# Bias copies on ScalarE, another order in SyncE's opening queue, later constants issued by ScalarE

**Trace summary.** How to read it: one execution, slowest core, us unless ns; L and a number is a source line. 1 busy time by engine, 2 the same in 40 slices (tenths; PEclk the granted TensorE clock), 3 DMA queues, 4 the chain that set the end, 5 groups by cost and what they waited for, 6 DMA issues and landing times. The chain is left out here.

```text
span 717.8 us, 20945 instructions
## 1 busy us (share of the span) xinstructions
PE 611.3 (85%) x6874; PEld 400.6 (56%) x6874; DVE 500.9 (70%) x1349; ACT 399.4 (56%) x837; POOL 387.0 (54%) x680
## 2 busy tenths in 40 slices
PE   1168888999999999999999999987898899899910
PEld 0024455666666666666666666554566566677710
DVE  7266676888888888888888888737799973123740
ACT  0114566677777776776776677675444534533520
POOL 8003454565665565565665665654124666776234
PEclk9997999999999999999999999999999999999975
DMA  2343334333333333333233333100321223542411
GB/s 64 73 119 94 102 94 109 78 81 84 90 77 89 80 80 89 77 84 90 72 85 88 74 86 81 34 18 10 110 59 30 60 67 109 154 131 72 132 44 35
DMA packets 95639, 57.53 MB, mean 80 GB/s; under 512 B 20438, under 2 KB 86311, under 8 KB 95568
## 3 DMA queue, kind: packets, MB, share of 16 engines
q1 hardware_dynamic: 93672, 53.14, 28.6%
q0 software_dynamic: 1920, 3.79, 1.7%
HBM read 32.04 MB, written 25.07 MB: 80 GB/s over the span
## 5 line engine op out<-in xcount | busy, mean ns | idle before, releaser
L1841 POOL TENSOR_SCALAR_AFFINE_SELECT probs<-probs 128x256 f32<-128x256 f32 (+1 forms) x384 | 190.0, 500 | 182.9 <-ACT probs L1055 172.1
L1055 ACT ACTIVATE probs<-bank 128x512 f32<-128x512 f32 x384 | 215.5, 597 | 60.2 <-PE bank L746 60.0
L1315 DVE TENSOR_REDUCE row_max<-bank 128x2 f32<-128x512 f32 (+8 forms) x384 | 192.8, 550 | 42.5 <-PE bank L723 40.6
L746 PE MATMUL bank<-q_ring,KM 128*128 128x256 bf16 (+1 forms) x1024 | 143.6, 249 | 14.1 <-DMA q_ring<-shift_out 9.3
L746 PEld LDWEIGHTS bank<-q_ring,KM 128*128 128x128 bf16 x1024 | 70.3, 98 | 75.1 <-issue 35.2
L710 PE MATMUL bank<-KM,q_ring 128*32 128x512 bf16 (+6 forms) x1536 | 95.6, 336 | 12.5 <-DMA KM<-stacked_parts 7.2
L761 PE MATMUL bank<-probs,V 128*32 128x256 f32 x1024 | 81.2, 390 | 2.1 <-POOL probs L1841 2.1
L1068 ACT ACTIVATE KM<-bank,fb 128x512 f32<-128x512 f32 x64 | 43.4, 685 | 55.0 <-PE bank L815 53.5
L815 PE MATMUL bank<-x1T_all,fw 128*128 128x512 f32 x128 | 65.5, 635 | 0.4 <-ACT KM L1068 0.4
L884 PEld LDWEIGHTS bank<-fw,KM 128*128 128x128 f32 x512 | 60.6, 194 | 4.5 <-issue 4.1
L884 PE MATMUL bank<-fw,KM 128*128 128x128 f32 x512 | 62.2, 279 | 0.0
(11 more groups left out here) (184 smaller groups left out, 1008.0 us busy)
## 6 DMA issues: line engine op xcount, KB each, us to landing
stacked_parts<-parts SPq DMA_DIRECT2D x128, 64.0 KB, 2.1
KM<-stacked_parts SPq DMA_DIRECT2D x128, 48.0 KB
q_ring<-stacked_parts SPq DMA_DIRECT2D x96, 48.0 KB
x_in<-in_L_attn_x SPq DMA_DIRECT2D x32, 128.0 KB, 2.2
stacked_parts<-parts SPq DMA_DIRECT2D x32, 128.0 KB, 2.0
x_rows<-x SPq DMA_DIRECT2D x32, 128.0 KB, 1.9
x_in<-x_rows SPq DMA_DIRECT2D x16, 256.0 KB, 3.1
w<-in_L_ffn_W SPq DMA_DIRECT2D x16, 256.0 KB, 3.1
```

The costliest lines, as they stand in the source:

```text
L746: mm = pe.matmul(score_ps[i % 2][:, h * width:(h + 1) * width], KM[b.mod][:, first + h, j, kb * P:(kb + 1) * P], QS[b.mod][:, j, kb * P:T] ...
L1055: act.activation(probs[:, i, :], score_ps[i % 2][:, :], ACT.Exp, scale=SCALE).then_inc(p_sb, 1)
L1315: reduced = dve.tensor_reduce(row_max[:, s, g0:g0 + count], max_ring[u % 2][:, at:at + count * keys].rearrange("p (g k) -> p g k", k=keys) ...
L1841: pool.affine_select(out=diag, in_=diag, pattern=[[0, heads], [1, P]], compare_op=ALU.is_ge, fill=0.0, base=0, channel_multiplier=-1).then ...
```

**Starting point.**

| | before |
|---|---|
| median of three runs | 716.06 us (714.98 to 717.11) |
| the profiled execution's own time | 719.49 us |
| its span in the trace | 717.8 us |
| PE busy | 611.3 us (85%) |
| DVE busy | 500.9 us (70%) |
| ACT busy | 399.4 us (56%) |
| POOL busy | 387.0 us (54%) |
| mean granted clock of TensorE | 0.964 |

**Computes.**

```python
def _L0_attn_ref(x, Wq, bq, Wk, bk, Wv, bv, Wo, bo):
    def proj(W, b):
        y = jnp.einsum('bth,oh->bto', x, W) + b
        return y.reshape(B, T, nh, hs).transpose(0, 2, 1, 3)
    Q = _apply_rope(proj(Wq, bq), cos, sin)   # real = cos * even - sin * odd
    K = _apply_rope(proj(Wk, bk), cos, sin)
    V = proj(Wv, bv)
    scores = jnp.einsum('bhqd,bhkd->bhqk', Q, K) * (1.0 / jnp.sqrt(jnp.asarray(hs, x.dtype)))
    scores = jnp.where(causal, scores, jnp.asarray(-10000000000.0, x.dtype))
    y = jnp.einsum('bhqk,bhkd->bhqd', jax.nn.softmax(scores, axis=-1), V)
    return jnp.einsum('bth,oh->bto', y.transpose(0, 2, 1, 3).reshape(B, T, H), Wo) + bo
...
x = _layernorm(x + _L0_attn_ref(x, ...), axis=-1)
x = _layernorm(x + _L0_ffn_ref(x, ...), axis=-1)   # router, top 2 of 8 experts, capacity, fallback
```

**Modification.** ScalarE instead of VectorE does the eight bias copies, as soon as the first loads are in. SyncE's opening queue takes the weights, bias rows and the identity first, then the angle tables; the two bias transfers and the zeros of the spare rows stand ahead of the other constants; the three copies of KM's spare rows move into the first `read_stacks`. The fourteen loads for the expert part and the four writes of zeros go from the end of SyncE's steps 1 to 5 to the end of ScalarE's steps 1 to 6: six, four, five, one, one and one of them, where SyncE had two and then four in each step.

```diff
@@ -457,56 +457,38 @@
                 sp.dma_start(x_in[f.mod][:, :, :],
                              x_dram[bass.ds(f.n, 1)].rearrange("o p s d -> p (o s) d")).then_inc(x_in_dma[f.par], 16)

-            def moe_load(dst, name):
-                flat = dst[tuple(slice(None) for _ in dst.shape)]
-                if name == "token_no":
-                    flat = val_parts[:, 0:3, :].rearrange("p v k -> p (v k)")
-                elif len(dst.shape) == 3:
-                    flat = flat.rearrange("p a b -> p (a b)")
-                sp.dma_start(flat, consts[name]).then_inc(moe_in, 16)
-
-            def clear_rows(n):
-                rows = slice(n * CLEAR_ROWS * P, (n + 1) * CLEAR_ROWS * P)
-                sp.dma_start(y_dram[rows, :].rearrange("(p c) d -> p (c d)", p=P), zeros[:, :]).then_inc(y_zero, 16)
-
-            def later_loads(n):
-
-                if n == 1:
-                    sp.dma_start(fb2[:, :], ins["L0_ffn_fb2"].partition_broadcast(P)).then_inc(moe_in, 16)
-                    sp.dma_start(b2[:, :, :], ins["L0_ffn_b2"].partition_broadcast(P)).then_inc(moe_in, 16)
-                elif n < 6:
-                    for dst, name in moe_loads[n - 2::4]:
-                        moe_load(dst, name)
-                    clear_rows(n - 2)
-
             load_x(seq(0))
+            for half, name in enumerate(("even", "odd")):
+                sp.dma_start(heads_loaded[half], consts[f"wqk_{name}"]).then_inc(first_in, 16)
+                sp.dma_start(bias_rows[:, half, :], consts[f"b_{name}"].rearrange("p o -> o p")).then_inc(first_in, 16)
+            load([(ident, "ident")], first_in)
             for half, name in enumerate(("cos", "sin")):
                 angles = consts[name][0:2 * GROUPS * ROT].rearrange("x (o t) -> x o t", o=1)
                 sp.dma_start(table_dram[half].rearrange("(x j) t -> x j t", j=JT),
                              angles.to_broadcast([2 * GROUPS * ROT, JT, T])).then_inc(tables_out, 16)
-            load([(ident, "ident")], first_in)
-            for half, name in enumerate(("even", "odd")):
-                sp.dma_start(heads_loaded[half], consts[f"wqk_{name}"]).then_inc(first_in, 16)
-                sp.dma_start(bias_rows[:, half, :], consts[f"b_{name}"].rearrange("p o -> o p")).then_inc(first_in, 16)
             sp.wait_ge(tables_out, 32)
             for half, table in enumerate((cos, sin)):
                 sp.dma_start(table[:, :], table_dram[half]).then_inc(tables_in, 16)
-            load(const_loads, const_in)
             sp.wait_ge(bias_set, 8)
             for half, bias in enumerate((b_even, b_odd)):
                 sp.dma_start(bias[:, :], bias_rows[:, 2 + half, :].rearrange("o (p u) -> o p u", u=1)).then_inc(bias_in, 16)
+            sp.wait_ge(cleared, 3)
+            for i in range(2):
+                sp.dma_start(stack_dram[i, len(Q_PARTS):, 0, 0:JT * ROT, :],
+                             zeros_bf[0:SHIFT_ROWS * JT, 0:T]).then_inc(spare_rows, 16)
+            load(const_loads, const_in)
             for s in range(QB):
                 sp.dma_start(bv[:, s, :], consts["bv"].partition_broadcast(P)).then_inc(const_in, 16)
             sp.dma_start(bo[:, :], ins["L0_attn_bo"].partition_broadcast(P)).then_inc(const_in, 16)
-            sp.wait_ge(cleared, 7)
-            for i in range(2):
-                sp.dma_start(stack_dram[i, len(Q_PARTS):, 0, 0:JT * ROT, :],
-                             zeros_bf[0:SHIFT_ROWS * JT, 0:T]).then_inc(spare_rows, 16)
-            sp.wait_ge(km_cleared, RING)
-            sp.wait_ge(km_picks, 2)
-            for i in range(1, RING):
-                sp.dma_start(KM[i][USED_ROWS:SLOT, :, :, :].rearrange("p g j t -> p (g j t)"),
-                             KM[0][USED_ROWS:SLOT, :, :, :].rearrange("p g j t -> p (g j t)")).then_inc(km_rows_in, 16)
+
+            def spread_picks():
+
+                sp.wait_ge(cleared, 7)
+                sp.wait_ge(km_cleared, RING)
+                sp.wait_ge(km_picks, 2)
+                for i in range(1, RING):
+                    sp.dma_start(KM[i][USED_ROWS:SLOT, :, :, :].rearrange("p g j t -> p (g j t)"),
+                                 KM[0][USED_ROWS:SLOT, :, :, :].rearrange("p g j t -> p (g j t)")).then_inc(km_rows_in, 16)

             def write_parts(f, ready, side, pairs, part, count):

@@ -525,6 +507,7 @@
                 if g_first == 0:
                     sp.wait_ge(stack_out[f.par], f.half * 16 * PART_WRITES + 16 * PART_WRITES)
                     if f.least == 0:
+                        spread_picks()
                         sp.wait_ge(spare_rows, 32)
                     if f.least >= RING:
                         sp.wait_ge(s_ps, f.n * TILES - 3 * TILES)
@@ -565,10 +548,6 @@
                 sp.wait_ge(x1_sb, z.n * QB + QB)
                 sp.dma_start(x1_seq[bass.ds(z.n, 1)].rearrange("o p s d -> p (o s) d"),
                              x1[z.par][:, :, :]).then_inc(x1_dma[z.par], 16)
-
-            def constants(f):
-                if 1 <= f.least < 6:
-                    later_loads(f.least)

             def step(q):
                 each(q, 0, load_next)
@@ -582,7 +561,6 @@
                 each(q, 0, read_stacks, 0, 1)
                 each(q, 2, read_shift)
                 each(q, 0, read_stacks, 1, GROUPS)
-                each(q, 0, constants)

             pipeline(sp, step)

@@ -1047,6 +1025,30 @@

         @block.scalar
         def _(act):
+            def moe_load(dst, name):
+                flat = dst[tuple(slice(None) for _ in dst.shape)]
+                if name == "token_no":
+                    flat = val_parts[:, 0:3, :].rearrange("p v k -> p (v k)")
+                elif len(dst.shape) == 3:
+                    flat = flat.rearrange("p a b -> p (a b)")
+                act.dma_start(flat, consts[name]).then_inc(moe_in, 16)
+
+            def clear_rows(n):
+                rows = slice(n * CLEAR_ROWS * P, (n + 1) * CLEAR_ROWS * P)
+                act.dma_start(y_dram[rows, :].rearrange("(p c) d -> p (c d)", p=P), zeros[:, :]).then_inc(y_zero, 16)
+
+            def constants(f):
+
+                if f.least == 1:
+                    act.dma_start(fb2[:, :], ins["L0_ffn_fb2"].partition_broadcast(P)).then_inc(moe_in, 16)
+                    act.dma_start(b2[:, :, :], ins["L0_ffn_b2"].partition_broadcast(P)).then_inc(moe_in, 16)
+                if 1 <= f.least < 4:
+                    for dst, name in moe_loads[f.least - 1::3]:
+                        moe_load(dst, name)
+                if 3 <= f.least < 7:
+                    act.wait_ge(cleared, 3)
+                    clear_rows(f.least - 3)
+
             def exps(b, *tiles):
                 for i in tiles:
                     if b.least >= 1 and i % 3 == 0:
@@ -1140,6 +1142,15 @@
                 if q[3] is None and q[4] is not None:
                     gelu(0, 2, 3)
                 each(q, 3, exps, 9, 10)
+                each(q, 0, constants)
+
+            act.wait_ge(first_in, FIRST)
+            for half in range(2):
+                by_row = bias_rows[:, 2 + half, :].rearrange("p (s g i u v) -> p s u g i v", s=2, g=GROUPS, u=2, v=2)
+                by_head = bias_rows[:, half, :].rearrange("p (s u g v i) -> p s u g i v", s=2, u=2, g=GROUPS, v=2)
+                for side in range(2):
+                    for upper in range(2):
+                        act.copy(by_row[:, side, upper], by_head[:, side, upper]).then_inc(bias_set, 1)

             pipeline(act, step)

@@ -1224,12 +1235,6 @@
                 for side in range(2):
                     for upper in range(2):
                         dve.tensor_copy(by_row[:, side, upper], by_head[:, side, upper]).then_inc(wqk_set, 1)
-            for half in range(2):
-                by_row = bias_rows[:, 2 + half, :].rearrange("p (s g i u v) -> p s u g i v", s=2, g=GROUPS, u=2, v=2)
-                by_head = bias_rows[:, half, :].rearrange("p (s u g v i) -> p s u g i v", s=2, u=2, g=GROUPS, v=2)
-                for side in range(2):
-                    for upper in range(2):
-                        dve.tensor_copy(by_row[:, side, upper], by_head[:, side, upper]).then_inc(bias_set, 1)
             dve.wait_ge(cleared, 7)

             def reciprocals(w):
```

**Forecast.** Where the change acts, SyncE's queue and the chain ahead of it were taken to set the pace, not TensorE; 5.5 us (opening) + 6.6 us (fill) = 12.1 us, 716.06 to 704.0 us, with 698.5 to 709.5 us 8 times in 10.

**Effect.** Faster: a run takes 1.5% less time than it did.

| | before | changed |
|---|---|---|
| median | 716.25 us (714.98 to 717.11, 4 runs) | 705.67 us (704.64 to 706.91, 4 runs) |
| ratio to before, 95% interval | | 0.9854 (0.9831 to 0.9878) |
| profiled execution, span | 719.49, 717.8 us | 706.21, 704.5 us |
| PE busy | 611.3 us (85%) | 608.7 us (86%) |
| mean granted clock | 0.964 | 0.968 |

A forecast was written before the change was run, and what follows sets the result against it.

The forecast's parts named there:

- The sum: Whole kernel: 5.5 us from the opening plus 6.6 us from the fill, 12.1 us, 716.06 to 704.0 us.
- The blocked copies: Opening: eight bias copies stand on VectorE for 7.65 us, one 3630 ns, median 162 ns, beside GpSimd's selections of 7.39 us.
- The opening, forecast 5.5 us: First step about 5.5 us earlier: SyncE past its bias wait about 8 us sooner, 2.4 us going to five constant loads.
- the prediction's first cause: Opening: bias copies on ScalarE end near 8 us, so SyncE gets past its bias wait about 8 us sooner.
- The fill, forecast 6.6 us: Steps 1 to 5: constants and zeros on SyncE hold back the next input; moving them wins 6.6 us.
- the 1.0 us counted for step 1: Fill, step 1: constants and zeros hold the next input back 1.0 us, all of it counted as won.
- 1.4 us each: Fill, the other four steps: 1.4 us of the 2.0 us hold-back won in each, as the wait for the shift remains.
- They should hide: Fill: the issues moved to ScalarE, busy for 9.54 of 16 us, should hide there.
- What was kept: After the fill: TensorE is the limit and keeps what was won.
- The way to the other side: Five issues ending ScalarE's step 3, some 2.3 us, delay copies and exponentials; denser TensorE clocks lower: 719 us; slower 0.02.

**Why the prediction was right in its sum, and which steps were off.**

**The main cause.** Two gains add. About 7 us (5.4 to 10.0) come from the opening. There GpSimd's two selections on KM, the operations that write its spare rows, held up eight small copies of the bias rows on VectorE, which took 7.65 us, and SyncE's queue stood waiting behind these copies. With the opening changed and the later constants on SyncE as before, the kernel took 709.65 us against 716.7; with the bias copies alone moved to ScalarE it took 712.79 us. About 5.4 us (3.6 to 6.7) come from the fill, the first steps of the pipeline, where SyncE's issues of constants and zeros had held back each next input by 1.0 us once and by 2.0 us in four steps: with only these moved to ScalarE the kernel took 712.50 us against 717.88. Together they are 12.4 us; the whole change measured 10.6 and, in a second comparison, 11.7 us.

**The sum.** Forecast were 5.5 us for the opening and 6.6 us for the fill, 12.1 us in all and 704.0 us; measured was 705.67. The first term was about 1.5 us too low and the second about 1.2 us too high, and that they nearly cancel is luck.

**The blocked copies: right, and shown.** The prediction read from the timeline that one of eight tiny copies lasted 3630 ns while the median took 162, beside two selections of GpSimd of 7.39 us. It named them only as running side by side, and it missed that a second copy lasted 3595 ns, beside the second selection. With the selections held until the copies were done, and both left on their engines, the copies took 0.76 us in all and the kernel 713.84 us against 716.7. The Trainium skill says in "SBUF — State Buffer", section "Who interferes with whom", that VectorE in a two-port mode, which a copy can enter, or with two SBUF inputs while GpSimd reads SBUF, shares an exclusive port pair with GpSimd, and that whichever issues second blocks fully. The trace agrees: the two long copies took 3.63 and 3.60 us and a subtraction of two SBUF tensors 3.29 us where 0.16 and 0.43 are usual, each ending within 0.3 us of the end of the selection beside it, while the `rot_even` operation, with its one full tensor from PSUM and the other from SBUF, took its usual 0.48 us beside the same selection.

**The opening, forecast 5.5 us: mis-sized.** The forecast was that SyncE gets past its wait for the bias copies 8 us sooner and loses 2.4 us of this to five constant loads, which now stand behind that wait. The runs give 7 us, by the time and by the first maxima (37.43 to 30.42 us, with the constants back on SyncE). SyncE was past its wait 8.5 us sooner, at 7.51 instead of 16.02 us, as ScalarE's copies ended at 5.82 us and not near 8. The five loads cost 2.3 us, as counted (10.21 to 12.51 us), but only 1.2 us of the lead were gone when the first stack read was issued (21.81 instead of 29.11 us), mostly because the issues of the second input and of the parts took 4.1 us instead of 5.0. They no longer stand directly behind the KM copies; that this is the reason is read from the traces, not tested. With only the copies moved to ScalarE the first maxima came at 32.65 us, so the prediction's first cause carries 4.8 us of the 7, and what is left, 2.2 us, goes to the queue's order. In the changed kernel itself the first maxima came 5.9 us sooner, near the forecast, because a cost that the forecast left out (the six loads, below) took 1.15 us back.

**The fill, forecast 6.6 us: right in mechanism, and high within its interval.** The step that failed is the 1.0 us counted for step 1: with only the constants moved, the input of sequence 3 was issued at 47.58 us against 47.24. The six loads that ScalarE issues in that step run beside the transfers of SyncE's stacks; SyncE had to wait 2.7 us instead of 1.5 for its writes to land, which took back what it had saved. For the other four steps 1.4 us each were counted, 5.6 us together, as the wait for the shift (rows that one sequence's scores need and that also pass through DRAM) was expected to remain. By the issue times they won 7.3 us. TensorE's wait for the shift shrank too: up to 130 us it came to 9.3 us in five waits before and to 1.6 us in one with only the constants moved. Some of the 7.3 us may be the clock: between the inputs of sequences 3 and 4 it was 0.67 before and 0.77 with the constants moved, which is worth up to 1.9 us. The net lead of 6.9 us at sequence 7 is more than the medians' 5.4 us (3.6 to 6.7). The profiled execution before was itself 3.2 us over the median of its kernel (719.49 to 716.25), so the two don't have to agree closer.

**"They should hide": not quite.** The prediction put the cost of the moved issues on ScalarE at nothing. In the changed kernel's timeline of ScalarE, step 3:

```profile
60.26 0.34 ACTq L1034 DMA_DIRECT2D fb<-in_fb  x1
...
62.09 0.47 ACTq L1038 DMA_DIRECT2D kept_outputs<-zeros  x1
62.65 0.37 ACT L1077 COPY xT<-bank 128x256 f32<-128x256 f32 x1 [1.59 <-issue]
```

The copy of the transposed input waited 1.59 us with the constants' issues in front of it (the transposes had ended at 60.4 us). And the six loads of step 1 delayed the first maxima by 1.15 us, as their transfers run beside the first stack reads; with only the constants moved, where the loads met the last reads and the next writes, the delay was 2.5 us (37.43 to 39.91). With all loads in step 1, and so none in steps 2 and 3, the kernel took 705.06 us against 706.14: the medians differ by 1.1 us, the intervals overlap, and the runs don't settle what is lost here. The Trainium skill says in "DMA: Bandwidth & Descriptors", section "Issuing engines are not separate DMA queues", that transfers from different issuing engines share the same 16 DMA engines and that spreading them saves only issue time. The starts of the first maxima agree, at 30.42, 31.57 and 32.54 us with none, six and fourteen of the loads beside the reads.

**What was kept.** TensorE being the limit after the fill, the lead was expected to stay. It did: 12.78 us at sequence 7, 12.25 at sequence 12 and 13.3 at the end of the profiled spans, and in a second trace of the changed kernel 14.7, 13.6 and 13.2.

**The way to the other side** was a longer time at less than the full clock, and late ScalarE copies, to 719 us. Of these only the late copy came, 1.59 us in step 3. The mean granted clock of the changed kernel was 0.961 to 0.968 over its runs, that of the kernel before 0.957 to 0.966; a TensorE busy for 15.94 us of 16 had clock 1.00 in that stretch.

**What to carry to other kernels.**

Look at the minimum, median and maximum of a group of tiny copies: one copy of thousands of ns among copies of 162 ns was here a wait on another engine, and moving either side cured it. While a pipeline fills, the engine that issues the transfers can be the limit although no busy share shows it: compare the end of its last issue in a step with its next input, and move what is not needed yet to an engine that waits anyway. Count the moved transfers too: issued beside transfers that others wait for, they delayed these by 1.15 to 2.5 us here, and one step of five gave nothing.

**What the runs showed of the hardware.**

By the timing, VectorE copies were held up not only by GpSimd's selections but also by its memsets; no run took the memsets away. In the opening of the kernel before, five of the weight copies, 128x32 elements each (all four of `wqk_even` and the first of `wqk_odd`), were started at 6.3 to 6.6 us and ended between 8.10 and 8.19 us, just after GpSimd's last memset of KM (1.04 + 7.03 = 8.07 us). The copies one by one (ns min/median/max, first and last start):

```profile
L1226 DVE COPY wqk_even<-probs x4: 1625/1721/1789, 6.3 to 6.5; 128x32 f32<-128x32 f32 x4
L1226 DVE COPY wqk_odd<-probs x4: 164/171/1561, 6.6 to 8.2; 128x32 f32<-128x32 f32 x4
```

ScalarE's copies of the same bias rows took 217 to 224 ns, 34% more than VectorE's free ones, and its cast beside a selection took its usual 0.40 us. A 128x256 subtraction with both inputs in SBUF took 3.28 to 3.29 us beside a selection in each of the kernels whose bias came early, and 0.43 us where it came after. The addition before it, also of two SBUF tensors, met the last 0.3 us of the first selection and took 0.59 us instead of 0.42.
